# A graph network of six attention layers: the walk tables and the first node phase as one unrolled stage, the one-hot tables built inside the first edge pass

### Which function is being tuned?

```python
h = jnp.maximum(_layernorm(x, axis=-1), 0.0)
x = x + _L0_gnn_ref(h, edge_index, ...)   # 8 heads of 32
h = jnp.maximum(_layernorm(x, axis=-1), 0.0)
x = x + _L1_gnn_ref(h, ..., src, dst)     # two layers
...                                       # _L2: one layer, _L3: two layers

# one attention layer (from _L0)
hh = (x @ W).reshape(n, H, D)
s_src = jnp.einsum('nhd,hd->nh', hh, a_src)
s_dst = jnp.einsum('nhd,hd->nh', hh, a_dst)
scores = jax.nn.leaky_relu(s_src[src] + s_dst[dst], negative_slope=0.2)
m = jax.ops.segment_max(scores, dst, num_segments=n)
e = jnp.exp(scores - m[dst])
denom = jax.ops.segment_sum(e, dst, num_segments=n)
alpha = e / denom[dst]
out = jax.ops.segment_sum(hh[src] * alpha[:, :, None], dst, num_segments=n)
```

### What was edited?

`prepare` and the node phase of n = 0 are replaced by `front`, one block in which the 25 tiles are unrolled and the steps of the walk stand between them. The projection is made from max(x - mean, 0), and the inverse deviation is multiplied in afterwards (`inv_0`), in the table and where node phase 1 reads h. Both one-hot tables are now built in pass 0, slot by slot, by VectorE: `onehot_T` three groups ahead, and the bytes as eight compares into the buffer that ScalarE widens from; SyncE stores them to DRAM for the later passes, and pass 0 doesn't load them.

```diff
-                for g, p, k in groups_at(behind):
-                    dve.wait_ge(*st[f"oh_out{p}"].at(16 * k))
-                    v.tensor_tensor(flat[:, p, :, :], sb["iota"][:, :].unsqueeze(1).to_broadcast([P, GROUP, P]),
-                                    sb["dst_in_block"][:, bass.ds(g * GROUP, GROUP)].unsqueeze(2).to_broadcast(
-                                        [P, GROUP, P]), ALU.is_equal).then_inc(st["oh_flat"].sem, 1)
-                    dve.wait_ge(*st[f"oh_in{p}"].at(16 * (k + 1)))
-                    v.tensor_scalar(sb["onehot_T"][:, bass.ds(g * GE, GE)], dst_bcast[:, p, :], sb["lane"][:, 0:1],
-                                    None, ALU.is_equal).then_inc(st["oh_used"].sem, 1)
...
+WALK_AT, MARKS_AT = 7, 11
+def front(nc, ctx, sb, io):
...
+        @blk.sync
...
+            for t in range(BLOCKS):
+                sp.wait_ge(pre_done, t + 1)
+                sp.dma_start(io["h_mid"][t * P:(t + 1) * P, :], h[:, t % R, :]).then_inc(s_h[t % R], 16)
+                if t + R < BLOCKS:
+                    load_x(t + R)
+                if t >= 3:
+                    store_table(t - 3)
...
+        @blk.vector
+        def _(dve):
+            def tile(t):
+                k = t % R
+                dve.wait_ge(s_x[k], 16 * (t // R + 1))
+                v.bn_stats(small[:, k, 0:6], x_in[:, k, :])
+                v.drain()
+                if t >= R:
+                    dve.wait_ge(inv_std, t - R + 1)
+                    dve.wait_ge(hT_ps, t - R + 1)
+                    dve.wait_ge(s_h[k], 16 * (t // R))
+                v.bn_aggr(small[:, k, 6:8], small[:, k, 0:6]).then_inc(variance, 1)
+                v.drain()
+                v.tensor_scalar(h[:, k, :], x_in[:, k, :], small[:, k, 6:7], 0.0, ALU.subtract,
+                                ALU.max).then_inc(pre_done, 1)
...
+            v.memset(sb["chain_pen"][:, :, :], 0.0)
+            units_of_walk()
+            tile(0)
+            weights()
+            for t in range(1, BLOCKS):
+                tile(t)
+                if t == WALK_AT:
+                    numbers_of_walk()
+                if t == MARKS_AT:
+                    marks()
+                if t == MARKS_AT + 2:
+                    copy_table(0)
+                    copy_table(1)
+                if t == MARKS_AT + 5:
+                    copy_table(2)
+                    copy_table(3)
+                if t == MARKS_AT + 8:
+                    chain_numbers()
...
 def edge_pass(nc, st, io, sb, n):
...
+            def nodes_onehot(c, ahead):
+                g, p = c.no + ahead, (c.p + ahead) % 2
+                dve.wait_ge(*st[f"oh_in{p}"].at(16 * (c.half + (c.p + ahead) // 2 + 1)))
+                v.tensor_scalar(sb["onehot_T"][:, bass.ds(g * GE, GE)], dst_bcast[:, p, :], sb["lane"][:, 0:1],
+                                None, ALU.is_equal).then_inc(st["oh_used"].sem, 1)
+
+            def edges_onehot(c):
+                g = c.no
+                if c.at_least(2):
+                    dve.wait_ge(*st["onehot"].at(g - 1))
+                    dve.wait_ge(*st[f"oh_out{c.p}"].at(16 * c.half))
+                for s in range(GROUP):
+                    m = v.tensor_scalar(bytes_in[:, c.p, s * P:(s + 1) * P], iota_short[:, :],
+                                        sb["dst_in_block"][:, bass.ds(g * GROUP + s, 1)], None, ALU.is_equal)
+                m.then_inc(st["oh_flat"].sem, 1)
...
                 if not c.at_least(1):
+                    if n == 0:
+                        v.tensor_copy(iota_short[:, :], sb["iota"][:, :])
+                        for k in range(3):
+                            nodes_onehot(c, k)
                     split_er()
...
                     exponents(c)
                 if c.within(1) and copied:
                     source_logits(c, 1)
+                if n == 0 and c.within(0):
+                    edges_onehot(c)
+                if n == 0 and c.within(3):
+                    nodes_onehot(c, 3)
```

More of the change, by code:

```diff
@@ L457, in rows @@
             return bass.ds(t.no * P, P)
-        def groups_at(behind, ahead=0):
-            if n != 0:
-                return []
-            t = behind(-ahead, always=True)
-            return [(2 * t.no + p, p, t.no) for p in range(2)
-                    if t.first >= 0 and (not t.known or 2 * t.no + p < GROUPS)]
         @blk.sync
@@ L481, in slot @@
                         sp.dma_start(dst, src).then_inc(st["w_in"].sem, 16)
-                for g, p, _ in groups_at(behind, 1):
-                    sp.wait_ge(*st["oh_used"].at(g - 1))
-                    sp.dma_start(dst_bcast[:, p, :], io["dst_local"][bass.ds(g * GE, GE)].partition_broadcast(
-                        P)).then_inc(st[f"oh_in{p}"].sem, 16)
                 t = behind(last + 1)
@@ L889, in node_phase, with tmp, sem, _ @@
         st[f"tb{k}"].base += 16 * tb_stores * tiles
+WALK_AT, MARKS_AT = 7, 11
+def front(nc, ctx, sb, io):
+    L = LAYERS[0]
+    F, H, R = L.feat, L.heads, NODE_RING
+    row_of = io["walk_rows"]
+    W = WALK_ROWS * P * UE
+    with ExitStack() as c:
+        def tmp(name, shape, dt=F32):
+            return c.enter_context(nc.sbuf_tensor("f_" + name, shape, dt))
+        def sem(name):
+            return ctx.enter_context(nc.semaphore("front_" + name))
+        last = tmp("last_dst", [P, UNITS - 1], I32)
+        leave = tmp("leave_step", [P, UNITS - 1])
+        iota_units = tmp("iota_units", [P, UNITS - 1])
+        passed = tmp("passed", [P, WALK_ROWS, UNITS - 1])
+        step_no = tmp("step_no", [P, WALK_ROWS])
+        unit_f = tmp("unit_f", [P, WALK_ROWS])
+        unit_i = sb["unit_i"]
+        block_f = tmp("block_f", [P, WALK_ROWS])
+        block_i = tmp("block_i", [P, WALK_ROWS], I32)
+        src_rows = tmp("src_rows", [P, WALK_ROWS, UE], I32)
+        dst_rows = tmp("dst_rows", [P, WALK_ROWS, UE], I32)
+        dst_before = tmp("dst_before", [P, WALK_ROWS, UE], I32)
+        dst_after = tmp("dst_after", [P, WALK_ROWS, UE], I32)
+        src_f = tmp("src_f", [P, WALK_ROWS, UE])
+        dst_f = tmp("dst_f", [P, WALK_ROWS, UE])
+        dst_bf = tmp("dst_bf", [P, WALK_ROWS, UE], BF16)
+        starts = tmp("starts", [P, WALK_ROWS, UE])
+        ends = tmp("ends", [P, WALK_ROWS, UE])
+        pen = tmp("pen", [P, WALK_ROWS, UNIT, 4, P], BF16)
+        other = tmp("other", [P, WALK_ROWS, UNIT, 2, P])
+        chain = tmp("chain", [P, 2, WALK_ROWS, UNIT])
+        chain_rows = tmp("chain_rows", [MAX_HEADS, 2, STEPS])
+        goes = tmp("goes", [P, GROUPS])
+        first_row = tmp("first_row", [P, P])
+        x_in = tmp("x_in", [P, R, DIM])
+        h = tmp("h", [P, R, DIM])
+        small = tmp("small", [P, R, 10])
+        hT = tmp("hT", [P, R, DIM])
+        tb = tmp("tb", [P, R, L.row])
+        wx = tmp("wx", [P, L.chunks, L.proj])
+        wtmp = tmp("wtmp", [P, 2, L.chunks, F])
+        avec = tmp("avec", [P, 2, F])
+        ps_hT = [c.enter_context(nc.psum_tensor(f"f_ps_hT{k}", [P, 512], F32)) for k in range(R)]
+        ps_proj = [c.enter_context(nc.psum_tensor(f"f_ps_proj{k}", [P, 512], F32)) for k in range(2)]
+        ps_turn = [c.enter_context(nc.psum_tensor(f"f_ps_turn{k}", [P, 512], F32)) for k in range(2)]
+        s_walk_in, s_ident, s_const, s_w = (sem(n) for n in ("walk_in", "ident_in", "const_in", "w_in"))
+        s_x = [sem(f"x_in{k}") for k in range(R)]
+        s_h = [sem(f"h_out{k}") for k in range(R)]
+        s_tb = [sem(f"tb_out{k}") for k in range(R)]
+        w_ready, pre_done, hT_ps, hT_sb, proj_ps, table_sb, variance, inv_std = (
+            sem(n) for n in ("w_ready", "pre_done", "hT_ps", "hT_sb", "proj_ps", "table_sb", "variance", "inv_std"))
+        s_t, s_b, s_seq, s_sh, s_bi = (sem(n) for n in (
+            "unit_index", "block_store", "walk_dst_store", "shifted", "block_row"))
+        s_g = [sem("src_got"), sem("dst_got")]
+        s_walk, s_mark, s_pen, s_turned, s_copied, s_link, s_chain, s_goes = (sem(n) for n in (
+            "walk_f_ready", "marks_ready", "pen_store", "tables_turned", "tables_copied",
+            "chain_store", "chain_rows_in", "goes_ready"))
+        blk = c.enter_context(nc.Block())
+        @blk.sync
+        def _(sp):
+            def load_x(t):
+                sp.dma_start(x_in[:, t % R, :], io["x"][t * P:(t + 1) * P, :]).then_inc(s_x[t % R], 16)
+            def store_table(t):
+                sp.wait_ge(table_sb, t + 1)
+                sp.dma_start(io["rows0"][t * P:(t + 1) * P, :], tb[:, t % R, :]).then_inc(s_tb[t % R], 16)
+            sp.dma_start(last[:, :], io["dst_last"].partition_broadcast(P)).then_inc(s_walk_in, 16)
+            sp.dma_start(iota_units[:, :], io["iota"][0:UNITS - 1].partition_broadcast(P)).then_inc(s_walk_in, 16)
+            sp.dma_start(step_no[:, :], io["step_no"][:, :]).then_inc(s_walk_in, 16)
+            for t in range(R):
+                load_x(t)
+            sp.dma_start(sb["iota"][:, :], io["iota"][0:P].partition_broadcast(P)).then_inc(s_const, 16)
```

(259 more changed lines are left out.)

201 lines of the change are left out of this document (5 added, 196 removed).

### What does the profiler show before the change?

The page is one execution under the profiler, slowest core; times in us unless marked ns, Lnnn a source line. Parts: engine busy times, 40 slices in busy tenths (PEclk is TensorE's granted clock), DMA queues, the critical chain, the costliest instruction groups (busy, mean ns, idle before and its releaser), DMA issues. The chain is left out here.

```text
span 4299.1 us, 78504 instructions
## 1 busy us (share of the span) xinstructions
PE 3471.9 (81%) x15162; PEld 2497.2 (58%) x15163; DVE 2840.2 (66%) x9434; ACT 2536.0 (59%) x7614; POOL 2629.0 (61%) x2900
## 2 busy tenths in 40 slices
PE   2488988559999977888876998865999995698894
PEld 1256666337777765666654665643777774465663
DVE  5867677768888865655554545466878888444445
ACT  0177777349999964555534555533788882455552
POOL 1277777257777607777726777724777750677772
PEclk9877777779999986777786667777999998667776
DMA  4644444257777715544454444446777763344444
GB/s 132 207 127 128 127 128 127 96 180 220 222 219 219 203 52 142 144 144 141 143 158 129 119 120 119 119 126 200 223 221 220 221 182 90 108 118 119 120 119 131
DMA packets 338188, 651.83 MB, mean 152 GB/s; under 512 B 71785, under 2 KB 200138, under 8 KB 338058
## 3 DMA queue, kind: packets, MB, share of 16 engines
q0 software_dynamic: 155168, 467.51, 39.0%
q1 hardware_dynamic: 172688, 174.30, 13.5%
q10 hardware_dynamic: 10202, 8.69, 0.6%
HBM read 592.44 MB, written 57.78 MB: 151 GB/s over the span
## 5 line engine op out<-in xcount | busy, mean ns | idle before, releaser
L1000 POOL DMA_INDIRECT e_rows<-dram_rows_table,src_of x2640 | 2499.7, 947 | 1164.7 <-issue 744.7
L1237 PE MATMUL e_ps_sum<-e_rows,e_onehot 128*128 128x260 f32 (+3 forms) x7040 | 2289.0, 468 | 41.3 <-DVE acc L1133 33.3
L1237 PEld LDWEIGHTS e_ps_sum<-e_rows,e_onehot 128*128 128x128 f32 x7040 | 1480.2, 227 | 327.2 <-issue 60.9
L1316 ACT ACTIVATE e_rows<-e_rows 128x64 f32<-128x64 f32 (+3 forms) x5500 | 1611.1, 377 | 0.2
L1284 ACT ACTIVATE e_onehot_T<-onehot_nodes 128x1024 bf16 (+1 forms) x330 | 347.9, 1054 | 1009.5 <-PE e_ps_logits L1207 962.9
L1133 DVE TENSOR_TENSOR acc<-acc,e_ps_sum 128x520 f32 (+3 forms) x1320 | 671.8, 509 | 253.4 <-issue 112.7
L1051 DVE TENSOR_TENSOR_SCAN e_ps_logits<-e_pens,e_ps_logits 8x128 f32<-8x128 bf16 (+2 forms) x330 | 137.9, 418 | 452.3 <-PE e_ps_logits L1197 449.0
L1323 ACT ACTIVATE e_onehot<-e_bytes_in 128x1024 f32<-128x1024 uint8 x330 | 345.7, 1047 | 55.8 <-PE e_ps_sum L1237 55.8
L1113 DVE TENSOR_TENSOR e_rows<-e_rows,e_ps_weights 128x512 f32<-128x512 f32 (+1 forms) x660 | 343.3, 556 | 0.0
L858 PE MATMUL n_ps_proj<-n_wx,n_hT 128*128 128x258 f32 (+5 forms) x1100 | 329.1, 444 | 0.0
L845 PE MATMUL n_ps_hT<-ident,n_h 128*128 128x128 f32 x400 | 85.2, 321 | 273.0 <-DVE n_h L535 207.4
(11 more groups left out here) (163 smaller groups left out, 3440.8 us busy)
## 6 DMA issues: line engine op xcount, KB each, us to landing
e_rows<-dram_rows_table,src_of POOLq DMA_INDIRECT x2640
e_bytes_in<-dram_onehot SPq DMA_DIRECT2D x330, 128.0 KB
e_pens<-dram_pen SPq DMA_DIRECT2D x1265, 8.0 KB
n_dst_bcast<-dram_dst_local SPq DMA_DIRECT2D x55, 256.0 KB, 3.7
e_ea_in<-in_edge_attr SPq DMA_DIRECT2D x55, 256.0 KB
dram_rows_table<-n_tb SPq DMA_DIRECT2D x75, 128.5 KB, 2.5
dram_x_mid<-n_x_out SPq DMA_DIRECT2D x75, 128.0 KB, 2.2
n_in_x<-dram_x_mid SPq DMA_DIRECT2D x75, 128.0 KB, 2.5
```

Of the source, the lines that this page charges most:

```text
L1000: nc.gpsimd.indirect_dma_start(out=rows[r][:, s, 0:L.row], out_offset=None, in_=io[f"rows{n}"][:, :], in_offset=bass.IndirectOffsetOnAxis( ...
L1237: mm = nc.tensor.matmul(ps_sum[k % sum_bufs][:, 512 * h:512 * h + HALF], onehot[:, q, s, :], rows[r][:, s, HALF * h:HALF * (h + 1)], start ...
L1316: m = nc.scalar.activation(R[:, s, h * D:(h + 1) * D], R[:, s, h * D:(h + 1) * D], ACT.Copy, scale=R[:, s, F + h:F + h + 1])
```

### What were the times without the change?

| what | value |
|---|---|
| median of three runs | 4302.5 us |
| the profiled execution | 4300.93 us, its span 4299.1 us |
| granted TensorE clock, mean | 0.815 |
| busy share PE / DVE / ACT / POOL | 81% / 66% / 59% / 61% |
| `e_rows` gathers (L1000, POOL), all passes | 2640 of 947 ns |
| 400 to 700 us, inside pass 0: DVE / ACT / POOL busy | 69 to 73% / 75% / 76% |

### Faster or slower?

The edit saved 1.1% of the run time.

The changed kernel takes 4252.1 us (median of four runs, 4250.3 to 4256.3), the kernel before 4302.4 us beside it: a ratio of 0.9889, 95% interval 0.9877 to 0.9902. That is 50 us less; the forecast was 65 us less.

The account below looks back on a forecast made before the run. The prediction took VectorE's table work to pace the first node phase and GpSimd's gathers to pace pass 0. Sum: 4302.5 - 107 + 6 + 35 = 4237 us, 4195 to 4285 in 8 of 10 cases.

Parts of the forecast that it names:

- the first gather comes earlier: Start of pass 0: its first gather was forecast at about 92 us instead of 199.1 us, 107 us earlier.
- tables built before the first slot: Start of pass 0: the three tables built before the first slot cost about 6 us.
- the rest of pass 0: VectorE's slots in pass 0: about 0.6 us a slot stays, over 55 groups, a loss of 35 us.
- up to the next node phase: Whole forecast change through pass 0: its three terms together, - 107 + 6 + 35 us.
- The early start: Before pass 0: about 12 us of start, 25 tiles, about 12 us of waits and final stores; gather at about 92 us.
- the term of the tiles: First node phase: 25 tiles at about 2.7 us, 2.0 us of it projection, the rest transposes, an estimate.
- A gather of 0.95 us and 0.30 us of issue: GpSimd paces pass 0: 1.25 us a gather, 8 per group, 10.0 us a group, 55 groups.
- The compares: VectorE's slot in pass 0: eight added compares at 0.13 to 0.15 us; with the 0.75 us node one-hot, 1.8 us together.
- The hidden part: VectorE's scan in pass 0: its wait for TensorE, 1.1 us a slot, swallows most of the added 1.8 us.
- about 0.6 us a slot stays, times 55 is 35 us: Pass 0: added VectorE work left after the scan's wait swallows most of it, a loss of 35 us.
- the forecast's own rule: VectorE's slot in pass 0: added instruction time, less the scan's 1.1 us wait for TensorE, stays; about 0.6 us forecast.
- The rival of the forecast: Pass 0: compares not hidden, 2.5 us a slot, 138 us, about 4340 us; chance of slower by over 0.2%: 0.06.

### Why was the prediction right in sign and range, and which steps missed?

The kernel got faster because pass 0 starts 125.3 us earlier: VectorE's 108 us of table work no longer pace the 25 tiles of the first node phase, and the steps that build the walk stand between the tiles instead of ahead of them. By the timelines 36.0 us of it lie ahead of the first tile's variance, 75.6 us in the tiles and 13.7 us behind the last one; no run took the parts of the change apart. The kernel got faster by only 50 us because pass 0 gave back 80 us, 35 us of it for fetching VectorE's loop anew in each round. The profiled spans split at three points: the first gather of pass 0, the first scan of VectorE in it, and the first variance of the next node phase.

| step | forecast | measured |
|---|---|---|
| the first gather comes earlier | -107 us | -125.3 us (199.1 to 73.8 us) |
| tables built before the first slot | +6 us | +5.9 us (12.5 to 18.4 us from gather to scan) |
| the rest of pass 0 | +35 us | +74.1 us (567.6 to 641.7 us) |
| up to the next node phase | -66 us | -45.3 us (779.1 to 733.9 us) |

- The early start held, and was priced too low. The forecast added up 12 us of start, 25 tiles at 2.7 us (67.5 us) and 12 us of waits for the walk and the final stores. The trace shows the first projection at 15.4 us, 46.3 us for the 25 tiles, and 12.1 us of waits: 8.4 us for the walk's marks, 3.7 us from the last projection to the first gather. So the term of the tiles missed most. It took 2.0 us of projection a tile from a trace in which the projections stood between long waits, 50.3 us for 25 tiles; here the same 100 matmuls took 32.7 us, 459 ns each instead of 661. The four of a tile still took 2.0 us in the first tiles and after the wait of 8.4 us, and 1.1 us once several tiles had followed each other closely. The granted clock doesn't explain it, since it was the higher one before, 1.00 from 60 to 160 us, against 0.84 from 15 to 36 us and 0.92 from 46 to 74 us after. Why they ran faster was not tried apart.
- The 6 us for the tables built ahead of the first slot were right in size. In the trace they are 2.2 us of building and 6.3 us of waits for the loads that the tables are built from, less a wait of 2.6 us for gathers that fell away.
- "A gather of 0.95 us and 0.30 us of issue" set the pace of pass 0 before; it did not after. From 400 to 700 us GpSimd waited 51.1 us, up to 3.1 us at a time, for TensorE to free the ring (the buffers of four groups that the gathers fill), where no such wait had been over 0.3 us. The loop of VectorE and TensorE became the limit.
- The compares were priced too low: 1.73 us a slot, not 1.1. They had been counted at 0.13 to 0.15 us apiece from a row of another operation of 128x128, with a constant as its operand; in place they took 0.215 us. Fewer columns would not have saved them: eight compares of 8 columns still took 1.2 us. The hidden part was right in kind: the 1.1 us a slot in which VectorE's scan waited for TensorE disappeared.
- The step that failed is the loss in pass 0, "about 0.6 us a slot stays, times 55 is 35 us" (0.6 times 55 is 33), since it counts instructions' durations alone. The excess over it is mainly the code itself. VectorE's loop of four slots grew from 209 to 288 instructions, 39 packets of instructions were fetched from 320 to 660 us where 3 had been, and VectorE stood still for 2.2 to 2.9 us at every jump back, with shorter waits in the slot after it. With 80 drains put ahead of the loop, and nothing else changed, the packets fell to 3, the stalls vanished, and the kernel took 4225.0 us, a ratio of 0.9812 instead of 0.9889. In that run the rest of pass 0 took 606.3 us, 38.7 us over the kernel before, against the 35 us forecast. So of the 74.1 us the refetch is 35.4 us, and the other 38.7 us came with the tables in the loop.
- That the 38.7 us lie near the forecast 35 us is luck. With the compares and the node one-hot at their measured 2.47 us, the forecast's own rule, 1.1 us of it hidden, would give 1.4 us a slot and 75 us; 0.7 us a slot stayed, so about 1.8 us was hidden. A price too low and a hidden part too small cancelled.
- How the 38.7 us are made up is not shown. With the drains and the compares cut to 8 columns the rest of pass 0 took 577.9 us, 10.3 us over the kernel before, so 28.4 us went with 0.5 us of VectorE's slot; but TensorE's granted clock rose with that edit from 0.67 to 0.74 (0.75 in the kernel before), and its matmuls of the sums fell from 573 to 547 ns (535). Both are large enough to matter, as estimates: 0.5 us in 55 slots is 27 us, and 26 ns for each of 16 matmuls in 55 slots is 23 us. No run parts them. The 10.3 us left are about as much as the gathers' longer time, 980 ns instead of 949, 440 times: 13.6 us.

The Trainium skill, page "Runtime: NRT & Kernel Launch", section "Instruction fetch mechanics", says that most engines hold 512 instructions, fetched in blocks of 256, and that a taken branch to a block the engine doesn't hold waits for a fetch. This case's trace agrees in kind: about five packets and a wait of over 2 us in each round, gone when the loop began elsewhere. By that page's figures, as an estimate, 288 instructions lie in two blocks or in three by where they begin, and 209 never in three. The runs show that the place decides at 288 instructions; they don't show where the border of a block lies.

The rival of the forecast was that the compares are not hidden at all, because they lengthen the loop of VectorE and TensorE or hold up the gathers: 138 us and 4340 us. In size it did not come about, as the whole loss in pass 0 was 80 us, and 35.4 us of it was the refetch. In kind part of it did: the loop became the limit, and the gathers took 979 ns instead of 949. The two misses, 18 us more gained in front and 39 us more lost in pass 0, partly cancel. That is why the total lies only 15 us from the forecast (19 us in the profiled execution, at 4256.3 us the longest of the four), and it is partly luck.

### What carries over to other kernels?

Count the instructions of an engine's loop body as well as their durations: what is added to a loop can make its code be fetched anew in every round, and the wait shows as "issue" at the first instruction after the jump, with packets on the instruction queue. Where that is seen, moving the loop by some cheap instructions ahead of it is a one-line test. Price a small instruction from its own kind in place: the compares cost 0.215 us where a row of another operation of the same shape had suggested 0.14, and a sixteenth of the columns still cost 0.15. And the wait in one row is not the whole slack of a slot: 1.1 us was counted on here, about 1.8 us of 2.5 us was hidden, and the 0.7 us that stayed made 38.7 us over 55 slots.

### What did the runs show of the hardware?

- A refetch cost 3.1 us a round on average (12 rounds of 46.5 us against 43.3 us), and it is a matter of placement: the same 288 instructions of VectorE's loop ran with 39 packets of instructions in 340 us or, with 80 drains ahead of them, with 3.
- A VectorE compare of 128x8 took 0.15 us back to back, of 128x128 0.215 us: a sixteenth of the columns for seven tenths of the time.
- Gathers on GpSimd take longer beside the table work, 979 ns on average against 949. Nearly all of the excess lies in those that overlap the node one-hot, VectorE's compare of 128x1024 that takes 0.75 us: in pass 0 of the changed kernel the 57 gathers that overlap it took 1.20 us on average, the 383 others 0.947 us. With the drains and the narrow compares a gather issued during it took 1.34 us. They stand side by side; no run took the node one-hot away to prove it.
- TensorE's granted clock and its matmuls of the sums, 320 to 660 us:

| kernel | granted clock | TensorE busy | one matmul of the sums |
|---|---|---|---|
| before the change | 0.75 | 304 us | 535 ns |
| after the change | 0.68 | 281 us | 568 ns |
| with the 80 drains | 0.67 | 305 us | 573 ns |
| with compares of 8 columns | 0.76 | 278 us | 519 ns |
| with both | 0.74 | 301 us | 547 ns |

The clock doesn't follow the refetch, since it is the same with the drains and without them, and it doesn't follow TensorE's busy time. It was lower in the two kernels with compares of 128 columns. The narrow compares also leave other values in the one-hot table that TensorE reads, and which of the two moved the clock was not tried.
